# Moving the recurrence's input side into the last attention slots of a fused attention and GRU kernel

### What does this kernel compute?

```python
# x: (4, 512, 512), cond: (4, 512)
scale, shift = split(cond[:, None] @ W_emb + b_emb)
xn = rms_norm(x, g_norm) * (1 + scale) + shift
q, k, v = heads(xn @ W_qkv)                  # 16 heads of 32
q, k = rms_norm(q, g_q), rms_norm(k, g_k)
o = softmax(q @ k.T * 32 ** -0.5) @ v        # over 512 tokens
x = x + o + o @ W_out
# a GRU over the 512 tokens, starting from cond
for t in range(512):
    gi = x[:, t] @ W_ih + b_ih
    gh = h @ W_hh + b_hh
    r, z = sigmoid(gi_r + gh_r), sigmoid(gi_z + gh_z)
    n = tanh(gi_n + r * gh_n)
    h = (1 - z) * n + z * h
    hs[:, t] = h
return x + hs
```

### Which lines change?

The input side of block 0 for batches 0, 1 and 2 moves into attention slots 65, 66 and 67, in pieces between other matmuls, and that of batch 3 into slot 69. The last group of four quads (the last four heads of batch 3) is normalized, projected and added to the residual in quarters of 128 tokens: quarter 0 in slot 68, quarter 1 in slot 69, quarters 2 and 3 in slot 70. Only the image of batch 0 of block 1 still stands before the recurrence; the one of batch 1 runs in pieces in steps 0 to 5. The ring's constant parts are no longer written by DVE and POOL but by DMAs from a small tile `blank`: 16 of its 36 steps before the recurrence and two more in each of steps 1 to 10. To make room for this, attention tiles share memory with other parts of the ring. The small preparations of the recurrence on DVE move into slot 62, and two of the four first fetches are issued from ACT's queue. In all slots, the transposes of q and k come behind the product with the values instead of ahead of it, the second projection matmul one bank earlier, and ACT copies q and k after its first exponential; in the last slots the transpose of the reciprocals comes after all four scores instead of after the first.

```diff
+            xnT = attention_only.enter_context(nc.sbuf_tensor("xnT", [P, 2, KT, T], F32))
+            xr = attention_only.enter_context(nc.sbuf_tensor("xr", [P, TT, D], F32))
+            sq = attention_only.enter_context(nc.sbuf_tensor("sq", [P, 2, 2 * P], F32))
+            v_sb = attention_only.enter_context(nc.sbuf_tensor("v_sb", [P, G, TT, P], F32))
...
+        LAST_GROUP = ALL_QUADS - TT
+        GI0_SLOT, Y0_SLOT = ALL_TILES + 1, LAST_GROUP + LAG + 2
+        EARLY_RING = 2 * WAVE
...
+        def gi_step(n, b):
+            return 6 * (b - 1) if n == 1 else BLK * (n - 1) - LEAD + 6 * b
+        gi_steps = {gi_step(n, b) + i: (n, b, i) for n in range(1, N_BLK) for b in range(B) for i in range(6) if (n, b) != (1, 0)}
+        evac_steps = {gi_step(n, b) + 6: (n, b) for n in range(1, N_BLK) for b in range(B) if (n, b) != (1, 0)}
+        fetch_steps = {BLK * n - (FETCH_LEAD if n > 1 else 11) + due: (n, due) for n in range(1, N_BLK) for due in range(16)}
...
-            sp.wait_ge(s["seeds_clear"], 2)
+            def fill(first, end, landed):
+                sp.dma_start(seeds[:, first:end, :], blank[:].unsqueeze(1).broadcast_to([P, end - first, GCOL])).then_inc(landed, 16)
+            sp.wait_ge(s["blank_ready"], 1)
+            sp.wait_ge(s["proj_done"], ALL_TILES)
+            fill(0, EARLY_RING, ld_blank)
             for b in range(B):
                 spill(0, b)
             sp.wait_ge(st_gi, 16 * B)
-            for wave in range(4):
-                for j in range(4):
-                    fetch(0, wave, j)
+            sp.wait_ge(ld_blank, 16)
+            for j in (0, 1):
+                fetch(sp, 0, 0, j)
+            for j in range(4):
+                fetch(sp, 0, 1, j)
             spill(1, 0)
+            sp.wait_ge(s["pv_done"], ALL_QUADS)
+            sp.wait_ge(s["ptev_act"], 2 * ALL_QUADS)
+            sp.wait_ge(s["exp_done"], 4 * ALL_QUADS)
             for step in range(T):
                 m, u = divmod(step, BLK)
-                n, due = divmod(step + FETCH_LEAD, BLK)
-                if 1 <= n < N_BLK and due < 16:
+                if 1 <= step <= 10:
+                    sp.wait_ge(s["seeded"], step + 2)
+                    first = EARLY_RING + 2 * (step - 1)
+                    fill(first, first + 2, ld_blank_mid if step <= 4 else ld_blank_rest)
+                if 6 <= step < 10:
+                    if step == 6:
+                        sp.wait_ge(ld_blank_mid, 16 * 4)
+                    fetch(sp, 0, 2, step - 6)
+                if 12 <= step < 16:
+                    if step == 12:
+                        sp.wait_ge(ld_blank_rest, 16 * 6)
+                    fetch(sp, 0, 3, step - 12)
...
+                if done >= LAST_GROUP:
+                    q = done - LAST_GROUP
+                    tokens = slice(P * q, P * q + P)
+                    await_on_pool(s["oq_ready"], q + 1)
+                    nc.gpsimd.tensor_tensor(xT[:, 1, G - 1, tokens], xT[:, 1, G - 1, tokens], oT[:, G - 1, tokens],
+                                            ALU.add).then_inc(s["ox_last"], 1)
...
-            nc.gpsimd.memset(seeds[:, RING // 2:RING, 0:2 * P], 0.0).then_inc(s["seeds_clear"], 1)
...
+            def quarter_projection(b, q, c, k, bank):
+                return nc.tensor.matmul(ps[:, bank, P * c:P * c + P], wout[:, k, P * c:P * c + P],
+                                        oT[:, k, P * q:P * q + P], start=(k == 0), stop=(k == KT - 1))
...
+            def last_slots(slot, parts):
+                if slot in (GI0_SLOT, GI0_SLOT + 1, GI0_SLOT + 2, Y0_SLOT + 1):
+                    b = B - 1 if slot > Y0_SLOT else slot - GI0_SLOT
+                    if 0 in parts:
+                        pe.wait_ge(ld_wih, 16)
+                        pe.wait_ge(s["qkT_ready"], ALL_TILES)
+                        pe.wait_ge(s["x1_ready"], FULL_Y + (b == B - 1))
+                        if b > 0:
+                            pe.wait_ge(s["gi_evac"], b)
+                    for i in parts:
+                        gi_piece(0, b, i, PM)
+                elif slot == Y0_SLOT:
+                    if 0 in parts:
+                        pe.wait_ge(ld_wout, 16)
+                        pe.wait_ge(s["oq_ready"], 1)
+                        pe.wait_ge(s["gi_evac"], B - 1)
+                    for c in [p // 2 if p < 3 else p - 1 for p in parts if p not in (1, 5)]:
+                        for k in range(KT):
+                            last = quarter_projection(B - 1, 0, c, k, PM)
+                        if c == KT - 1:
+                            last.then_inc(s["y_done"], 1)
+            def last_quarter(q, bank):
+                pe.wait_ge(s["oq_ready"], q + 1)
+                for c in range(KT):
+                    for k in range(KT):
+                        last = quarter_projection(B - 1, q, c, k, bank)
...
-                        if hh == 0 and i >= ALL_TILES:
-                            transpose_rexp()
-                if slot >= LAG and i < ALL_TILES:
-                    transpose_qk(i)
+                if i >= ALL_TILES - 2 and m < ALL_QUADS:
+                    transpose_rexp()
...
+                if slot >= LAG and i < ALL_TILES:
+                    transpose_qk(i)
+                last_slots(slot, (0, 1))
+                if slot == Y0_SLOT + 1:
+                    last_slots(slot, range(2, 6))
...
-                    if n < ALL_TILES and hh == 1:
+                    if n < ALL_TILES and hh == 0:
                         project(1)
+                    if slot != Y0_SLOT + 1 and hh == 1:
+                        last_slots(slot, (2,))
+                    if slot != Y0_SLOT + 1 and hh == 3:
+                        last_slots(slot, (3, 4, 5))
+                if slot == Y0_SLOT + 1:
+                    pe.wait_ge(s["gi_evac"], B)
+                    last_quarter(1, PM)
+                if slot == Y0_SLOT + 2:
+                    last_quarter(2, SC[2])
+                    last_quarter(3, SC[3])
...
-            pe.wait_ge(s["oT_ready"], B * G + 1)
-            for c in range(KT):
-                out_projection(c, SC[c])
-            pe.wait_ge(ld_wih, 16)
...
-            pe.wait_ge(s["x1_ready"], B * KT)
-            for bank in range(6):
-                for j in range(4):
-                    last = nc.tensor.matmul(ps[QD * j:QD * j + B, bank, 0:P], ident[:, 0:B], ident[:],
-                                            start=True, stop=True, tile_position=(0, QD * j))
-            last.then_inc(s["banks_open"], 1)
-            for n, b in ((0, 0), (0, 1), (0, 2), (0, 3), (1, 0), (1, 1)):
-                if B * n + b >= 2:
-                    pe.wait_ge(s["gi_evac"], B * n + b - 1)
-                for piece in PIECES:
-                    for k, gates in piece:
-                        last = gi_piece(k, gates, b, n, GI_BANKS[b % 2])
-                last.then_inc(s["gi_done"], 1)
+            def open_banks(banks):
+                for bank in banks:
+                    for j in range(4):
+                        last = nc.tensor.matmul(ps[QD * j:QD * j + B, bank, 0:P], ident[:, 0:B], ident[:],
+                                                start=True, stop=True, tile_position=(0, QD * j))
+                return last
+            pe.wait_ge(s["r_ready"], ALL_QUADS)
+            pe.wait_ge(s["x1_ready"], FULL_Y + 3)
+            open_banks((0, 1, 2, 4, 5))
+            for i in range(6):
+                gi_piece(1, 0, i, GI_BANKS[0])
+            pe.wait_ge(s["x1_ready"], FULL_Y + 4)
+            open_banks((3,)).then_inc(s["banks_open"], 1)
...
-                if slot >= LAG and i < ALL_TILES:
-                    evacuate_qk(i)
                 if 0 <= m < ALL_QUADS:
                     for hh in range(4):
+                        if hh == 1 and i < ALL_TILES:
+                            evacuate_qk(i)
...
+            act.wait_ge(st_gi, 16 * B)
+            act.wait_ge(ld_blank, 16)
+            for j in (2, 3):
+                fetch(act, 0, 0, j)
...
+            def quarter_residual(q, bank):
+                tokens = slice(P * q, P * q + P)
+                dve.wait_ge(s["ox_last"], q + 1)
+                dve.wait_ge(s["ox_ready"], KT * B - 1)
+                dve.wait_ge(s["y_done"], FULL_Y + q + 1)
+                nc.vector.tensor_tensor(x1T[:, :, B - 1, tokens], ps[:, bank, :].rearrange("p (c t) -> p c t", t=P),
+                                        xT[:, 1, :, tokens], ALU.add).then_inc(s["x1_ready"], 1)
+            def normalize_last(q):
+                tokens = slice(P * q, P * q + P)
+                dve.wait_ge(s["pv_done"], LAST_GROUP + q + 1)
+                dve.wait_ge(s["r_ready"], LAST_GROUP + q + 1)
+                nc.vector.tensor_tensor(oT[:, G - 1, tokens], ps[:, PO, tokens], rT_sb[:, 1, tokens],
+                                        ALU.mult).then_inc(s["oq_ready"], 1)
...
+                if slot == GI0_SLOT + 1:
+                    dve.wait_ge(s["bias_ready"], 1)
+                if GI0_SLOT < slot <= GI0_SLOT + 3:
```

(146 more changed lines are left out.)

4 lines of the change are left out of this document (removed).

### What did one profiled run look like?

One profiled execution on the slowest core, in us unless ns is written; L12 is line 12 of the kernel. 1 busy time (PEld: TensorE's weight loads), 2 busy tenths in 40 slices (PEclk: granted clock), 3 DMA queues, 4 the chain that ended last, 5 costly groups with the idle time before them and its releaser, 6 DMA issues.

```text
span 2183.8 us, 129719 instructions
## 1 busy us (share of the span) xinstructions
PE 2121.6 (97%) x58385; PEld 1693.5 (78%) x58385; DVE 1246.5 (57%) x4456; ACT 1121.3 (51%) x4603; POOL 198.6 (9%) x225
## 2 busy tenths in 40 slices
PE   8999999999899999999999999999999999999997
PEld 5665666655688888888888888888888888888776
DVE  4765656657355555555555555555555555555554
ACT  5775766656244444444444444444444444444444
POOL 4442433322100000000000000000000000000000
PEclk9999999999999999999999999999999999999999
DMA  6000000001100001000000000010100000010000
GB/s 220 1 21 1 2 20 2 2 1 59 39 20 22 23 20 30 17 27 19 28 18 26 22 25 26 17 31 16 30 16 28 18 29 19 25 29 18 23 5 13
DMA packets 42439, 54.90 MB, mean 25 GB/s; under 512 B 8064, under 2 KB 35740, under 8 KB 41884
## 3 DMA queue, kind: packets, MB, share of 16 engines
q1 hardware_dynamic: 41012, 43.40, 6.3%
q0 software_dynamic: 528, 3.15, 0.4%
q10 hardware_dynamic: 344, 0.05, 0.0%
HBM read 29.80 MB, written 16.78 MB: 21 GB/s over the span
## 4 chain that ended last, share of the span: by engine, by line
PE 90%; DVE 4%; ACT 3%; issue 2%; DMA 1%; POOL 1%; SPq 0%; POOLq 0%; ACTq 0%; DVEq 0%
PE ps L526 58%; PE ps L428 7%; PE ps L512 7%; PE ps L334 7%; PE ps L449 3%; PE ps L465 3%; PE ps L396 3%; DVE znT L874 2%; DVE xb L885 1%; ACT z_trip L709 1%; ACT xb L712 1%; DMA x1T<-in_L_cond_W_emb 0%; POOL qk_rs L311 0%; PE ps L550 0%; DMA seeds<-gi_spill 0%
## 5 line engine op out<-in xcount | busy, mean ns | idle before, releaser
L526 PE MATMUL ps<-wqkv,xb 128*4 128x128 f32 x49152 | 1462.2, 273 | 35.8 <-DVE xb L885 27.3
L526 PEld LDWEIGHTS ps<-wqkv,xb 128*4 128x4 f32 x49152 | 1221.3, 87 | 255.1 <-DVE xb L885 149.0
L709 ACT ACTIVATE z_trip<-znT 128x8 f32<-128x8 f32 x1024 | 219.4, 214 | 365.1 <-DVE znT L874 365.1
L885 DVE TENSOR_TENSOR_SCAN xb<-z_trip,xb 128x24 f32<-128x24 f32 x1024 | 213.4, 208 | 259.9 <-ACT xb L712 259.9
L890 DVE STREAM_TRANSPOSE rT<-ps 128x128 f32<-128x128 f32 x512 | 162.4, 317 | 344.9 <-PE ps L526 344.9
L874 DVE STREAM_TRANSPOSE znT<-ps 128x128 f32<-128x128 f32 x1024 | 313.2, 306 | 64.6 <-PE ps L526 4.0
L703 ACT ACTIVATE r_pair<-rT 128x16 f32<-128x16 f32 x512 | 111.9, 219 | 434.2 <-DVE rT L890 434.2
L512 PE MATMUL ps<-wih,x1T 128*32 128x256 f32 (+1 forms) x4096 | 236.2, 326 | 0.0
L879 DVE TENSOR_TENSOR_SCAN ps<-r_pair,znT 128x16 f32<-128x16 f32 x1024 | 204.5, 200 | 36.1 <-DVE znT L874 1.4
L712 ACT ACTIVATE xb<-ps 128x16 f32<-128x16 f32 x1024 | 190.8, 186 | 21.5 <-DVE ps L879 1.3
L428 PE MATMUL ps<-wqkv,xnT 128*128 128x384 f32 x512 | 200.5, 498 | 1.0 <-ACT xnT L617 1.0
(11 more groups left out here) (75 smaller groups left out, 969.6 us busy)
## 6 DMA issues: line engine op xcount, KB each, us to landing
gi_spill<-gi_image SPq DMA_DIRECT2D x64, 192.0 KB, 2.1
seeds<-gi_spill SPq DMA_DIRECT2D x228, 32.0 KB
seeds<-gi_spill SPq DMA_DIRECT2D x284, 16.0 KB
out<-xb SPq DMA_DIRECT2D x60, 64.0 KB
wih<-in_L_cond_W_ih SPq DMA_DIRECT2D x1, 3072.0 KB, 14.6
xb<-in_x SPq DMA_DIRECT2D x3, 1024.0 KB, 5.8
wqkv<-in_L_cond_W_hh POOLq DMA_DIRECT2D x1, 3072.0 KB, 10.8
wqkv<-in_L_cond_W_qkv SPq DMA_DIRECT2D x3, 768.0 KB, 9.3
```

The source lines that it names most:

```text
L526: last = nc.tensor.matmul(ps[QD * j:QD * j + B, bank, 0:P], hist_flat[:, first:first + 3 * B - 2:3], weights, start=False, stop=False, ski ...
L709: nc.scalar.activation(z_trip[:, 8 * half:8 * half + 8, 2], znT[:, half, 0:16:2], ACT.Sigmoid).then_inc(s[z_name], 1)
L885: return nc.vector.tensor_tensor_scan(next_elements(step, half), z_trip[:].rearrange("p e s -> p (e s)")[:, 24 * half:24 * half + 24], ele ...
```

### How fast was the old version?

| | |
|---|---|
| time, median of 3 runs | 2192.39 us (2191.65 to 2194.3) |
| the profiled execution's own time | 2185.68 us |
| its span | 2183.8 us |
| PE busy | 2121.6 us (97%) |
| DVE, ACT, POOL busy | 1246.5, 1121.3, 198.6 us |
| chain that ended last | PE 90%, DVE 4%, ACT 3%, issue 2%, DMA 1% |
| first step of the recurrence, first matmul | at 576.54 us |

### Did it help?

The edit saved 1.0% of the run time.

The changed kernel takes 2170.14 us (median of 4 runs, 2167.47 to 2171.05) against 2192.02 us for the kernel before in the same comparison: a ratio of 0.9896, 95% interval 0.9879 to 0.9913, so 19 to 27 us faster.

What follows compares the result with a forecast made beforehand. It took a serial chain to bound the handover; 19 us saved there, 2 in the first step and 1 to 3 from the order, less up to 2.6, gave about 21 us, so 2171 us, range 2163 to 2180.

Steps and rivals of the forecast that it cites:

- Main cause: Handover before the first step: input side and quarter projections moved into the last slots cut 69 to 50 us, saving 19.
- The mis-sized term: Last slots with new work: three with an image 6.4 us each, slot 68 6.8, slot 69 10.3, slot 70 8.5.
- The order in all slots: New order in all attention slots: little to win, as TensorE is busy 98.04 of 100 us; 1 to 3 us saved.
- The first step: First step of the recurrence: no low clock without the roughly 4 us wait for seeds; 2.65 instead of 4.89 us, 2 saved.
- The pieces in steps 0 to 5: Image of batch 1, run in steps 0 to 5: costs up to 2.6 us given back.
- The way to a slower kernel: Ring filling and short quarter matmuls hold back first steps, reordered slots each stall 0.4 us: 2200 us; chance of slower 0.03.

### Why the prediction came out

It named 2171 us and 2170.14 was measured, but two steps of its sum were off by some 5 us each, in opposite directions, so the closeness is luck. The 21.9 us have two causes. The larger is the handover: with it alone the first step comes 14.9 us earlier, counted from the first scores. The smaller is the new order in the slots with projections: with it alone the first step comes 7.4 us earlier.

**Main cause, right in kind, its size too large.** The prediction said that the handover is a serial chain beside slots that are not full, and that moving the input side and half of the last projection into those slots saves 19 us, from 69 to 50 us between slot 65 and the first step. It saved 13.6 us (68.8 to 55.2). The mechanism is the one measured: with the new order taken out and all the rest of the change left, the kernel took 2176.21 us against 2192.07, and its first step came 14.0 us earlier, 14.9 counted from the first scores. The tail behind the last product with the values fell from 37.4 to 12.2 us while the last slots grew by 11.9 us. The store and the fetch of block 0 (4.05 us of landing and 4.3 us of store and issue ahead of it) left the chain: in the kernel after, the first seed is released by TensorE's bank opening at 554.67 us, while the fetches are issued from 539.2 us on. The mis-sized term is what the last slots cost with their new work. Slots with an image were put at 6.4 us and take 7.26, that with the first quarter 6.8 and 7.86, slot 65 6.4 and 9.1 (it waits for ScalarE's copies before its last scores and for q and k to leave the bank that the image needs). Slots without an image lasted 5.95 us, so an image of 2.60 us costs 1.31 net; the estimate had 0.45. Part of the miss is the pieces: with the third piece joined to the first two the slot took 6.98 us. That room was there at all was also measured: with the transpose of the reciprocals moved and no work added, those slots still lasted 5.76 us, because the last scores wait for a copy of ScalarE and the transposes for one exponential after the other.

**The order in all slots, far too small.** The prediction gave it 1 to 3 us, because TensorE was busy for 98.04 of 100 us there. With the new order alone the kernel took 2183.05 us against 2192.07, and slot 64 began 7.8 us earlier. All 58 slots with scores up to there, at 0.10 us, make 5.8. Nine of them gained 0.36 instead (seven of 7.81 us fell to 7.45, two of 9.03 to 8.67), 2.3 us more: there TensorE had also stood idle for q and k before it could transpose them, 5.1 us in all nine, and now does the values in that time. Its waits between 40 and 500 us fell from 5.1 to 2.0 us, and this is the part that a busy share can show. The step that failed is reading that share as all the room there is. The 0.19 us that the order removes in a slot lie between matmuls that the profile shows as busy, since their ends are modelled. The Trainium skill, in "Perfetto Trace Analysis", section "Identifying the Most-Contended Engine", warns that the busy share of matmuls is not a good measure of how near the limit TensorE is; this case agrees, with 7.09 us down to 6.99 at 98% busy.

What is saved in a plain slot is one passage from matmuls on parts of the array to full-array ones: a projection matmul took 0.84 us behind the product with the values and 0.65 elsewhere, and two transposes of q and k took 0.37 instead of 0.22 behind scores or values. Two controls bear this out. Pieces of the input side joined next to each other saved 0.28 us a slot, 0.14 for each of two changes removed. And the transposes moved alone saved the 0.19 too, but made the slot 7.17 us, as TensorE then lost 0.27 us in a wait for the second exponential; the second projection matmul moved alone left it at 7.09. The Trainium skill, "TensorEngine Tiling (Array Packing)", section "Key Properties", says that a change of tiling mode drains TensorE; the 0.14 to 0.19 us for a change here fit that. The traces also show that the weight load behind such a change starts no earlier than its matmul, and no run tells which of the two costs the time.

**The first step, right.** It was forecast to take 2.65 instead of 4.89 us, as TensorE would no longer idle ahead of it. It took 2.81 us, and the second step's matmuls came 2.1 us sooner after the first's. These lines of the kernel before show the cause (start us, us, engine, idle before; then from:to us, busy us by engine, granted clock):

```profile
576.54 4.89 PE L526 MATMUL ps<-wqkv,xb 128*4 128x128 f32 x96 [4.60 <-ACT ps L687]
```

```profile
576.54:581.43 4.89, 4.88 (x100) 3.64 (x104) 1.04 (x4) 2.26 (x6) 0.00 (x0) 0.56 0.30 88
```

TensorE stood for 4.60 us, and the granted clock of the step was 0.56: 0.50, which is the level of 1.2 GHz, up to 580.8 us, and then 1.00, that of 2.4 GHz. After, the wait is 0.80 us and the clock of the step 1.00:

```profile
555.42:558.23 2.81, 2.81 (x100) 2.76 (x104) 0.84 (x4) 2.27 (x6) 0.00 (x0) 1.00 0.21 76
```

The same holds in the other traces: with the old handover the clock was at 0.50 in the first step each time, with the new one it stayed at 1.00 and the step took 2.81 us.

**The pieces in steps 0 to 5, wrong.** They were to give back up to 2.6 us; in the kernel after they gave back nothing. The step with a piece lasts 2.66 + 0.43 = 3.09 us in the kernel after (558.66 to 561.75). A late step without one lasts as long:

```profile
2143.76 2.00 PE ps L611 x64
...
2145.78 0.33 DVE znT L984
...
2146.85 1.06 PE ps L611 x32
```

From 2143.76 to 2146.85 are 3.09 us; TensorE stands in the chain for 2.00 of them, and the rest goes through VectorE and ScalarE. TensorE waits there for the new state, and a piece fits into that wait; that the chain runs through the piece does not make it cost its length.

**The way to a slower kernel, taken only a little.** It was a ring filled by transfers that holds back the first steps, and reordered slots that stall by 0.4 us. The 17 steps behind the first, in ten of which the ring is filled, took 52.8 to 52.9 us in the five kernels with the old handover. In the three with the new one they took 53.4 (the whole change), 54.9 (the new order taken out) and 54.9 (pieces joined). So 0.6 to 2.1 us are lost there. The filling, the fetches that wait for it and the pieces of one image all lie in these steps, and no run tells them apart. No slot with a projection grew by more than 0.25 us with the whole change. With the transposes of q and k moved alone, though, plain slots did get 0.08 us longer.

### What carries over to other kernels?

When TensorE alternates between matmuls on parts of its array and full-array ones, lay the work out so that kinds stand together, and look for the loss in the chain as the same matmul taking longer behind another kind, not as idle time. Move such a group only together with something that fills the hole it opens: here one move alone lost 0.08 us a slot, the other did nothing, and both gained 0.10. Work put into idle time of a loop through several engines costs more than the idle time suggests (1.31 of 2.60 us here), so count the room from the loop's waits, not from busy time.

### What did the runs show of the hardware?

The steps are alike in all eight traces (median 3.09 to 3.10 us), but single steps take 0.1 to 0.8 us longer, mostly at different places in each trace. From the first step to the end the eight traces took 1607.3 (before), 1613.8 (after), 1610.4 (the order alone), 1609.0 (the handover alone), 1616.6 (only q and k behind the values), 1615.6 (only the projection matmul moved), 1618.8 (the reciprocals' transpose moved) and 1612.6 us (pieces joined), with the same steps but for the pieces of one image and the filling of the ring in three of them. The five with the old handover reach from 1607.3 to 1618.8 and the three with the new one from 1609.0 to 1613.8, so this sum does not tell the two apart. That of the kernel before happened to be the shortest, which is why the spans differ by only 14.5 us and the medians of the times by 21.9. Of one profiled execution each, marks within the trace tell more than the spans. What makes single steps longer was not found.
